# A four-pass LSTM as two chains of four batches, plain fp32 input products, and more products with zeros in TensorE's gaps

### What is the reference?

```python
# x: [64 batches, 128 nodes, 128 features]; every stage: x = layernorm(x + stage(x))
# stage 0: attention over the nodes; stage 1: graph mix; stage 2: MLP with two batch norms
# stage 3, here for the 8 batches of a core:
h = relu(adj @ (x @ Wg0 + bg0)); h = relu(adj @ (h @ Wg1 + bg1))
for p in range(1, 5):                       # pass p: windows of p nodes, p steps each
    nw = 128 // p
    wins = h[:, :nw * p].reshape(8 * nw, p, 128)
    # step t: g = x_t @ Wih.T + h @ Whh.T + bias; i, f, g, o
    #   c = sig(f) * c + sig(i) * tanh(g);  h = sig(o) * tanh(c)
    last = lstm_last(Wih[p-1], Whh[p-1], bih[p-1], bhh[p-1], wins)
    h[:, p-1:nw*p:p] = last                 # the next pass reads it
x = layernorm(x + h)
```

### What does the change do?

The LSTM becomes two chains of four batches in all four passes. Each chain has four banks, buffers and semaphores of its own, and the engines' instructions take the chains by turns, step by step. From pass two on every input product is one plain fp32 product, so the splitting of the states is gone; the input weights are split for pass one alone. VectorE lays the states for the later passes where ScalarE copied them. Sixteen products with zeros instead of 8 stand in the setup, some are put at six places of the loop's first turns and ten in the drain; those before passes 3 and 4 are gone and four are put before pass 2 in each chain. In the last norm half the scaling goes to ScalarE, and the first chain's sums are formed ahead of the second's.

```diff
-        CLOCK_SETUP = 8
+        CLOCK_SETUP = 16
...
+        CLOCK_GAPS = {(-1, "values", 0): (YB, 4), (0, "scores", 0): (S1, 6), (0, "transpose", 1): (YB, 8),
+                      (1, "transpose", 5): (YB, 6), (1, "transpose", 6): (YB, 6), (2, "scores", 8): (YB, 8)}
+        CLOCK_SUMS = 10
...
                     for stage, at in stages(t, TURN_PE):
+                        if (t.c, stage, at) in CLOCK_GAPS:
+                            keep_clock(pe, *CLOCK_GAPS[t.c, stage, at])
...
                 aggregate(y + 5)
+                need(pe, score_max, B)
+                keep_clock(pe, S1, CLOCK_SUMS)
                 mix(y + 4)
...
-        CLOCK_PASS = {2: 0, 3: 10, 4: 10}
+        CLOCK_PASS = {(1, 0): 0, (2, 0): 4, (2, 1): 4}
...
+                    if st.first and st.p > 1:
+                        need(pe, gate_out[st.a], st.gates_before)
+                        keep_clock(pe, st.banks[F_], CLOCK_PASS.get((st.p, st.a), 0))
+                        need(pe, h_full[st.a], st.s)
+                    if st.p > 1:
+                        need(pe, h_laid[st.a], LAID_FOR[st.p, st.t])
                     for gate in st.gates:
...
-                        if st.first and st.needs:
-
+                        bank_free(st, gate)
+                        out = st.banks[gate][:, 0:st.cols]
+                        if st.p > 1:
                             mm = pe.matmul(out, weights(st, lstm_w[:, 0], gate), st.full_input(),
-                                           start=True, stop=True)
+                                           start=True, stop=st.first)
...
-                for of_round in rounds:
-
-                    gates_of(of_round[0], of_round[0].gates)
-                    for st, after in zip(of_round, of_round[1:]):
-                        gates_of(after, after.gates[:1])
-                        tanh_of(st)
-                        gates_of(after, after.gates[1:])
-                    tanh_of(of_round[-1])
-                    relay_after(of_round[-1].p, of_round[-1].t)
+                for st in in_turn:
+                    gates_of(st)
+                    tanh_of(st)
+
+                for g in range(CHAINS):
+                    act.wait_ge(sh3, g + 1)
+                    for b in range(PB):
+                        at = slice(b * D, (b + 1) * D)
+                        op = act.activation(fin[g][:, at], fin_bank[2 * g][:, at], ACT.Identity,
+                                            bias=ln3_shift[g][:, b:b + 1], scale=ln3_rs[g][:, b:b + 1])
+                    op.then_inc(fin_scaled, 1)
...
-                    if st.p == 1:
-                        product(st.of_half(even), 0, 2, W2, h_full)
-                        product(st.of_half(odd), 1, 2, W2, h_kept)
-                        product(st.of_half(odd_hi), 1, 2, W2, h_hi)
-                        parts = [(odd_hi, odd_lo, 0, W2, 0, 1, odd, 0, 1, W2)]
...
+                    elif st.p == 1:
+                        product(some(even[a], 0, W2, 0, 1, W2), 0, 2, W2, h_full)
+                        product(some(odd[a], 0, W2, 0, 1, W2), 1, 2, W2, h_laid)
                     elif st.p == 2:
...
+                def lay_rest(st):
+
+                    a, third = st.a, W3 // 2
+                    if (st.p, st.t) == (2, 0):
+                        need(dve, h_full[a], 1)
+                        copy(a, some(in3[a], 0, W3, 0, 2, third), some(even[a], 0, W2, 0, 3, third))
...
+                        copy(a, natural(a, 0, 2, W2), some(even[a], 0, W2, 0, 1, W2))
+                    elif (st.p, st.t) == (3, 0):
+                        need(dve, h_laid[a], 10)
...
+                for st in in_turn:
                     cell_of(st)
                     state_of(st)
-                    if st.a == st.chunks - 1:
-                        relay_after(st.p, st.t)
-
-                for g in range(ETURNS):
-                    dve.wait_ge(sum_mm, g + 1)
+                    lay_rest(st)
+
+                for g in range(CHAINS):
                     for b in range(EB):
```

More of the change, by code:

```diff
@@ L1433, in build @@
[L1433 to L1438, removed]
+        even, odd, h_p2 = (tiles(n, [D, 1, CHAIN * W2]) for n in ("even", "odd", "h_p2"))
+        in3, in4 = tiles("in3", [D, 3, CHAIN * W3]), tiles("in4", [D, 4, CHAIN * W4])
@@ new lines, in sems, with some, natural @@
+        def sems(name):
+            return [sem(f"{name}{a}") for a in range(CHAINS)]
+        gate_mm, gate_out, cell_ops, cell_done, tanh_done, h_full, h_laid = map(sems, (
+            "gate_mm", "gate_out", "cell_ops", "cell_done", "tanh_done", "h_full", "h_laid"))
+        def some(tile, part, nw, first, step, count):
+            at = tile[:, part, :].rearrange("p (b w) -> p b w", w=nw)
+            return at[:, :, first:first + (count - 1) * step + 1:step]
+        def natural(a, first, step, count):
+            at = st_full[:, a * CHAIN * N:(a + 1) * CHAIN * N].rearrange("p (b n) -> p b n", n=N)
+            return at[:, :, first:first + (count - 1) * step + 1:step]
@@ L1440, in build, with __init__ @@
         class Step:
-            def __init__(self, n, a, p, t, batches, first_batch, prev, needs, splits, gates_before, mids_before):
-                self.n, self.a, self.p, self.t = n, a, p, t
+            def __init__(self, a, s, p, t, gates_before, mids_before):
+                self.a, self.s, self.p, self.t = a, s, p, t
                 self.first, self.last = t == 0, t == p - 1
[L1446 to L1451, removed]
+                self.nw = N // p
+                self.cols = CHAIN * self.nw
@@ L1452, in __init__ @@
                 self.gates = (I_, G_, O_) if self.first else (F_, I_, G_, O_)
                 self.gates_before, self.mids_before = gates_before, mids_before
[L1454 to L1455 removed]
+                self.banks = bank[GATES * a:GATES * (a + 1)]
             def gate_count(self, gate):
[L1459 removed]
+                return self.gates_before + self.gates.index(gate) + 1
@@ L1493, in build, with split_input @@
-        CLOCK_PASS = {2: 0, 3: 10, 4: 10}
[L1496 to L1514, removed]
+            def split_input(self):
+                return [natural_of[:, self.a * CHAIN * N:(self.a + 1) * CHAIN * N] for natural_of in (st_hi, st_lo)]
@@ new lines, in full_input @@
+            def full_input(self):
+                a, t = self.a, self.t
+                return {2: (even, odd)[t % 2][a][:, 0, :], 3: in3[a][:, t % 3, :], 4: in4[a][:, t, :]}[self.p]
+        LAID_FOR = {(2, 0): 0, (2, 1): 1, (3, 0): 2, (3, 1): 8, (3, 2): 9, (4, 0): 5, (4, 1): 14, (4, 2): 15, (4, 3): 16}
+        LAID_BY = {1: 1, 2: 10, 3: 17}
+        CLOCK_PASS = {(1, 0): 0, (2, 0): 4, (2, 1): 4}
+        steps = []
+        for a in range(CHAINS):
+            gates_before = mids_before = 0
+            steps.append([])
+            for p in range(1, STEPS + 1):
+                for t in range(p):
+                    st = Step(a, len(steps[a]), p, t, gates_before, mids_before)
@@ L1515, in build @@
                     gates_before += len(st.gates)
                     mids_before += not st.first
-                    steps.append(st)
-                    rounds[-1].append(st)
-        EB = GB
+                    steps[a].append(st)
+        in_turn = [steps[a][s] for s in range(len(steps[0])) for a in range(CHAINS)]
+        LAST = len(steps[0])
+        EB = CHAIN
         ET = EB * N
-        ETURNS = OWN // EB
-        SLOTS = ETURNS
-        fin_bank = steps[-2].banks[0:ETURNS]
+        PB = EB // 2
@@ L1527, in slots @@
+        PT = PB * N
+        PAIRS = OWN // PB
+        fin_bank = bank[0:PAIRS]
         def slots(name, shape):
-            return [sb(f"{name}{i}", shape, side="right", scope=ctx) for i in range(SLOTS)]
-        fin, ln3_st, ln3_mv, ln3_ve, ln3_rs = (slots(n, s) for n, s in (
+            return [sb(f"{name}{i}", shape, side="right", scope=ctx) for i in range(CHAINS)]
+        fin, ln3_st, ln3_mv, ln3_ve, ln3_rs, ln3_shift = (slots(n, s) for n, s in (
             ("fin", [N, ET]), ("ln3_st", [N, EB, 6]), ("ln3_mv", [N, EB, 2]), ("ln3_ve", [N, EB]),
-            ("ln3_rs", [N, EB])))
@@ L1540, in weights, with bank_free @@
                     return part[:, st.p - 1, gate * D:(gate + 1) * D]
-                def input_part(st):
-                    if st.first and st.needs:
[L1546 to L1554, removed]
+                def bank_free(st, gate):
+                    if st.s:
+                        before = steps[st.a][st.s - 1]
+                        if gate in before.gates:
+                            need(pe, gate_out[st.a], before.gate_count(gate))
@@ L1565, in input_part @@
                             hi, lo = st.split_input()
-                            pe.matmul(out, weights(st, wih_hi, gate), hi, start=True, stop=False)
-                            pe.matmul(out, weights(st, wih_lo, gate), hi, start=False, stop=False)
-                            mm = pe.matmul(out, weights(st, wih_hi, gate), lo, start=False, stop=st.first)
```

(70 more changed lines are left out.)

195 lines of the change are left out of this document (65 added, 130 removed).

### Where does the old version spend its time?

The page is one execution under the profiler, slowest core; times in us unless marked ns, Lnnn a source line. Parts: engine busy times, 40 slices in busy tenths (PEclk is TensorE's granted clock), DMA queues, the critical chain, the costliest instruction groups (busy, mean ns, idle before and its releaser), DMA issues. The chain is left out here.

```text
span 405.6 us, 10242 instructions; the slowest of 8 cores (399.6 to 405.6 us)
## 1 busy us (share of the span) xinstructions
PE 366.9 (90%) x3267; PEld 308.1 (76%) x3267; DVE 275.5 (68%) x1339; ACT 316.2 (78%) x763; POOL 230.7 (57%) x350
## 2 busy tenths in 40 slices
PE   5888799999999999999999999888689968889982
PEld 2457698999999999999999999877434426676671
DVE  5446667788788788788788789752645656366645
ACT  2368779999999999999999999845669733476660
POOL 4535867998898898898898886793100021000002
PEclk9588789999999999999999999998899999999997
DMA  2774635644653654654644542000050000000001
GB/s 84 161 191 108 176 70 129 152 108 108 145 128 96 145 121 98 148 116 102 151 100 114 131 93 67 2 2 1 1 207 2 1 0 2 0 0 2 0 2 52
DMA packets 38279, 33.59 MB, mean 83 GB/s; under 512 B 4177, under 2 KB 29650, under 8 KB 38098
## 3 DMA queue, kind: packets, MB, share of 16 engines
q1 hardware_dynamic: 38226, 32.94, 33.5%
HBM read 11.43 MB, written 0.52 MB: 29 GB/s over the span
## 5 line engine op out<-in xcount | busy, mean ns | idle before, releaser
L721 ACT ACTIVATE work_a<-work_a 128x128 f32<-128x128 f32 x256 | 89.8, 521 | 2.3 <-DVE work_a L911 2.1
L911 DVE CUSTOM_DVE_ANT_0 work_a<-bank,mask 128x128 f32<-128x128 f32 x256 | 58.9, 286 | 33.1 <-PE bank L508 19.2
L499 PE MATMUL bank<-w_l,work_a 128*128 128x128 f32 x384 | 56.2, 284 | 3.1 <-ACT work_a L682 3.1
L499 PEld LDWEIGHTS bank<-w_l,work_a 128*128 128x128 f32 x384 | 50.3, 195 | 5.4 <-ACT work_a L682 4.1
L676 ACT ACTIVATE probs_hi<-bank 128x512 f16<-128x512 f32 x64 | 45.6, 713 | 3.9 <-PE bank L508 3.9
L847 DVE SCALAR_TENSOR_TENSOR probs_lo<-bank,probs_hi 128x512 f16<-128x512 f32 x64 | 43.3, 677 | 7.2 <-ACT probs_hi L676 7.1
L567 PE MATMUL bank<-k_head,q_pairs 128*128 128x256 f32 x256 | 45.6, 302 | 2.4 <-issue 1.3
L682 ACT COPY work_a<-bank 128x384 f32<-128x384 f32 x64 | 38.2, 598 | 10.2 <-PE bank L472 10.2
L508 PE MATMUL bank<-ident,work_a 128*128 128x128 f32 x256 | 39.2, 276 | 5.4 <-ACT work_a L721 3.3
L567 PEld LDWEIGHTS bank<-k_head,q_pairs 128*128 128x128 f32 x256 | 38.2, 197 | 6.9 <-issue 4.4
L520 PEld LDWEIGHTS bank<-v_parts,probs_hi 128*128 128x128 f16 x768 | 38.4, 97 | 2.6 <-DVE probs_lo L847 1.2
(11 more groups left out here) (203 smaller groups left out, 1010.9 us busy)
## 6 DMA issues: line engine op xcount, KB each, us to landing
q_pairs<-q_parts SPq DMA_DIRECT2D x64, 128.0 KB, 2.3
k_head<-k_parts SPq DMA_DIRECT2D x64, 128.0 KB, 2.6
work_a<-in_xt SPq DMA_DIRECT2D x16, 256.0 KB, 3.8
k_head<-k_parts SPq DMA_DIRECT2D x64, 64.0 KB, 2.1
work_a<-in_x SPq DMA_DIRECT2D x16, 256.0 KB, 3.9
lstm_w<-in_lstm_w SPq DMA_DIRECT2D x1, 2048.0 KB, 9.1
out<-fin SPq DMA_DIRECT2D x2, 256.0 KB, 2.0
wqkv<-in_wqkv SPq DMA_DIRECT2D x1, 192.0 KB, 2.9
```

The source lines that it names most:

```text
L499: mm = pe.matmul(z_bank(y)[:, b * D:(b + 1) * D], agg3[:, b % 2, k * N:(k + 1) * N], w_l1[:, k, :], start=(k == 0), stop=(k == 2))
L721: e = act.activation(scores[:, b % 2, cols], scores[:, b % 2, cols], ACT.Exp, bias=neg_max[:, b % 2, h:h + 1], scale=-1.0)
L911: op = dve.tensor_tensor_reduce(scores[:, b % 2, cols], (S0, S1)[b % 2][:, cols], mask[:], -1.0, 3.0e38, ALU.add, ALU.min, neg_max[:, b % ...
```

### What were the times without the change?

| what | value |
|---|---|
| time, median of 3 runs | 407.07 us (406.37 to 407.78) |
| profiled execution's own time | 407.43 us |
| its span, slowest core (core 5) | 405.6 us, mean granted clock 0.957 |
| spans of the other seven cores | 399.6 to 404.2 us, clock 0.976 to 0.992 |
| busy: TensorE, ScalarE, VectorE, GpSimd | 366.9, 316.2, 275.5, 230.7 us |
| granted clock 9 to 22 us, and 30 to 32 us | 0.50, and 0.50 (0.82 or more in between) |
| granted clock 276 to 278 us | 0.50 |
| LSTM, first product to last state product | 350.09 to 396.53 us |
| from there to the end of the last scaling | to 403.1 us |

### Faster or slower?

The edit saved 2.3% of the run time.

The changed kernel takes 397.67 us (median), against 407.06 us before: 9.4 us less, ratio 0.977 (95% interval 0.974 to 0.979). The span of the slowest core fell from 405.6 us (core 5) to 395.4 us (core 0), and the spread over the eight cores from 6.0 to 2.4 us (before 399.6 to 405.6, after 393.0 to 395.4), with every mean granted clock at 0.992 or more.

The account below looks back on a forecast made before the run. The prediction took TensorE's half clock after waits to bound opening and drain, and the serial order on ScalarE and VectorE the LSTM; 407.07 - 2.3 - 2.0 - 1.8 gives 401.0 us, range 396.5 to 405.0.

Parts of the forecast that it names:

- The zero products: Opening and drain: TensorE works at half clock after waits; zero products in the waits give 2.3 us.
- where the prediction counted 1.1 us: Drain: the same twelve products took 2.93 us and 1.81 us; ScalarE idle meanwhile, so 1.1 us lie on the path.
- 2.3 us "of some 3": Opening and drain: the other cores had higher mean clocks, so of some 3 us only 2.3 us were counted.
- The LSTM: All four passes: 2 us less for the whole LSTM.
- TensorE is not the limit; the serial order on ScalarE and VectorE is: LSTM: the order of work on ScalarE and VectorE, not TensorE's products, sets the pace.
- a plain product of 128 columns for one of 0.145 us: LSTM passes 3 and 4: TensorE's products of a round are 16 of about 0.145 us.
- because the high and low parts are no longer formed: Passes 1 and 2 gain by this; six VectorE copies after pass 2's first step give about 1.5 us back.
- Pass 4: LSTM: a step of 3.96 us becomes 3.7 to 4.1 us for two chains, so almost no gain.
- The forecast step of 1.85 to 2.05 us: Pass 4, one chain: three gates, two VectorE products, the tanh and hand-overs make 1.85 to 2.05 us.
- The last norm: Kernel's end: statistics start without waiting (1.2 us), two scalings instead of eight end it; 6.6 us become about 4.8, 1.8 less.
- The risk that was named: Passes 3 and 4: TensorE at half clock without zero products, its products the longest link, about 410 us; slower 0.06.

### Why was the prediction right in direction and range, and which steps failed?

The 9.4 us have three sources: on the slowest core 4.6 us ahead of the second MLP product, from the zero products that keep TensorE's clock at 1.00; 3.5 us in the LSTM, from narrow chains together with plain products, which need no splitting; and 1.8 us from the last tanh to the end. With 0.3 us between, they make up the 10.2 us by which the slowest core's span fell (405.6 to 395.4). The prediction had 401.0 us within 396.5 to 405.0, faster by 6; the measured 397.67 us lies in that range, near its lower end.

**The zero products (forecast 2.3 us, measured 2.9 us in the mean, 4.6 us on the slowest core).** The mechanism was right. In the drain the six products after the wait (the twelve records that the prediction calls twelve products) take 1.60 instead of 2.93 us, at granted clock 1.00 instead of 0.50. The stretch to the next six is 1.5 us shorter, 1.7 us in the mean over the cores, where the prediction counted 1.1 us; another 1.0 us in the mean is gained ahead of it. With the added zero products alone taken out of the changed kernel the six took 2.90 us again on core 0, and the cores came to the second MLP product 4.8 us later in the mean than those of a kernel that kept them and is the same up to there, measured beside it. These sizes are of single executions: in the three kernels without the added products the cores came there at 293.4 to 296.0 us in the mean, in the five with them at 291.1 to 291.8 us, thus 1.6 to 4.9 us earlier. What failed was the step that counted 2.3 us "of some 3" because other cores had higher mean clocks. The metric is the slowest core, and that is the core that lost most to the clock (0.957 before); the zero products cut the spread of the spans from 6.0 to 2.4 us, which a mean doesn't show. The Trainium skill, "TensorE: Matmul & The Clock Gate", section "What's actually happening", says "the default state is throttled, and activity releases the throttle"; this trace agrees: after the wait of 2.48 us without products the clock was 0.50, and with ten zero products in that wait it stayed at 1.00. On 3 of the 24 cores of the kernels without the added products it stayed at 1.00 all the same.

**The LSTM (forecast 2.0 us, measured 3.5 us).** The step "TensorE is not the limit; the serial order on ScalarE and VectorE is" was wrong for passes 2 and 3. With the later steps' input products left out, a chain's step fell from 3.45 to 2.89 us in pass 2 and from 2.28 to 1.98 us in pass 3, and the LSTM became 2.4 us shorter; in pass 4 it stayed at 1.76 us. The prediction also took a plain product of 128 columns for one of 0.145 us; it shows as two records and takes 0.22 us, so that a round of 16 plain products (four gates, input and hidden, two chains) needs 3.57 us of TensorE, no less than the 3.53 us that the round took. TensorE was full in pass 4 too, and it bore this with its clock at 1.00: on cores with a clock of 0.81, in the changed kernel without the added zero products, the step took 2.13 us.

That passes 1 and 2 gain "because the high and low parts are no longer formed" is shown for half of pass 1 only. In the kernel before, with its old chunks, plain products put in and the low parts gone, pass 1 fell from 6.1 to 5.6 us, passes 2 and 3 grew by 0.2 and 0.3 us, and the time stayed (ratio 0.9995, 0.997 to 1.0015); what the missing low parts saved in passes 2 and 3 and what the wide plain products cost there can't be told apart by it. What pass 2 gained lies at its end; up to the last step's first gate it grew from 7.25 to 8.14 us. These are that gate, the first input products of pass 3 and the first gate of pass 3, before (core 5) and after (core 0):

```profile
364.42 0.48 ACT L1612 ACTIVATE act_f<-bank,gate_bias 128x256 f32<-128x256 f32 x1 [0.99 <-PE bank L1576]
...
368.51 1.96 PE L1562 MATMUL bank<-in,lstm_w 128*128 128x336 f32 x6 [0.68 <-DVE in L1696]
...
369.38 0.54 ACT L1612 ACTIVATE act_i<-bank,gate_bias 128x336 f32<-128x336 f32 x1 [1.23 <-PE bank L1562]
```

```profile
359.52 0.47 ACT L1598 ACTIVATE act_f<-bank,gate_bias 128x256 f32<-128x256 f32 x1 [0.75 <-PE bank L1553]
...
360.62 1.02 PE L1538 MATMUL bank<-in,lstm_w 128*128 128x168 f32 x6
...
362.13 0.38 ACT L1598 ACTIVATE act_i<-bank,gate_bias 128x168 f32<-128x168 f32 x1
```

From gate to gate it was 4.96 us and is 2.61 us; in the old chunks with plain products it was 4.6 us, in the chains with three rounded products 2.61 us. Before, pass 3 was one chunk of all eight batches, and its first products waited for the state of the second chunk; now the first chain's products run while the second chain is still in pass 2, and the gate waits for nothing. No run changed this border alone.

The chains by themselves didn't do it either: in two chains, with three rounded products and no splitting on VectorE, the LSTM took 43.7 us, against 44.4 us before and 40.9 us as changed. They gained 0.9, 2.1 and 0.1 us in passes 1 to 3 and lost 2.4 us in pass 4. Each half alone is worth 0.7 us or nothing, both together 3.5 us. The reason is the price of a product by its width: one plain product takes 0.43 us at 256 columns, 0.285 at 168 and 0.223 at 128, while three rounded ones take 0.35, 0.335 and 0.335 us. Chains of four batches cut the columns of passes 3 and 4 from 336 and 256 to 168 and 128, and there the plain product has become the cheaper one. The Trainium skill, "FP8 and Floating Point Precision", section "TensorE Precision Notes", has true fp32 as four passes through the array; by it, 4 x 256 columns at 2.4 GHz are an estimate of 0.427 us, and the trace has 0.43. The Trainium skill, "TensorE: Matmul & The Clock Gate", section "LDWEIGHTS (loading the stationary operand)", gives columns / 1.2 in ns for a weight load, an estimate of 107 ns for 128. In the trace the weight loads of the rounded products start every 0.111 us, as the products do, but each is 0.19 us long, and no run here changed the weights' width, so that the load sets this floor is not shown.

**Pass 4 (forecast almost nothing, measured 0.3 us).** Right, but in part by luck: the round came out shorter than the forecast of 3.7 to 4.1 us, 3.53 us against 3.96, and the second chain ends half a round after the first, which takes most of the round's gain back once. The forecast step of 1.85 to 2.05 us starts below its own terms: three gates of 0.37 us, two products of VectorE of 0.3 us and a tanh of 0.31 us are 2.02 us before any hand-over. The gate of 128 columns was priced by its duration, 0.37 us; it is 0.36 us long, but gates of a chain start every 0.25 us.

**The last norm (forecast 1.8 us, measured 1.8 us).** Right in sum, again in part by luck. From the last state product to the end of the last scaling, the stretch that was priced, 6.6 us became 5.2 us and not 4.8. Another 0.3 us came from the narrower tanh and state product ahead of it (1.06 to 0.74 us), which the forecast did not count. The first statistics now follow the last state product at once (1.25 us later before). With all scalings back on VectorE it took 6.2 to 6.3 us instead of 5.9 us from the last tanh to the last scaling, so sharing them is worth 0.4 us; the 1.1 us that remain are put down to the early statistics by subtraction.

**The risk that was named** was half clock in passes 3 and 4 after their zero products went, for 410 us. It didn't come: all eight cores show 1.00 there, with TensorE busy for nearly all of both passes (23.4 of 25 us on core 0). When the input products were left out, TensorE had gaps in those passes and did fall (0.72 in the mean over 6 us on one core).

What stays open is VectorE's splitting inside the new chains. Put back at a clock of 0.81 it cost 0.8 us, in passes 3 and 4. At 1.00 there are only whole spans: ten cores with a median of 396.0 us, against 394.0 us for the changed kernel's cores, which gives an estimate of some 2 us. So the missing splitting may be worth more of the 3.5 us than the passes above show; in which pass is not known. How the gain ahead of the drain divides over the six places of the opening wasn't tried either.

### What carries over to other kernels?

Price a matrix product by its width before choosing its form: here three rounded products cost 0.335 us at 168 as at 128 columns, and one plain fp32 product fell with its columns, so the better form changed between 256 and 168 columns. A change of form and a change of tiling can each be worth little alone (0 and 0.7 us) and 3.5 us together, so try the pair. Look at the borders between stages: where a chain goes on without waiting for the other, the stretch across one of them fell from 5.0 to 2.6 us. For a time set by the slowest of eight cores, read the clock losses of the slowest core and the spread of the spans, not the mean.

### What did the runs show of the hardware that was not expected?

- Rounded (fp32r) products with weights of 128 columns start every 0.111 us at 128 and at 168 columns, 0.118 us at 256 and 0.152 us at 336: between 128 and 168 columns their time doesn't follow the columns.
- One plain fp32 product is two records in the profile; a count of eight for four gates is not eight products.
- Gates of ScalarE that wait for nothing start closer together than they are long: 0.25 us against 0.36 us at 128 columns.
- Identical programs lose their clock at different places on different cores: without the added zero products the six products of the drain took 2.90 us on core 0 and 1.58 us on core 7 of one run.
